# Order of the first weight split, an early activation, PSUM homes of the last batch's router steps, and a later unit matrix, in a decoder layer with 64 experts

### Which function is being tuned?

```python
x = layernorm(x + mhsa(norm(x)*ln_g + ln_b, Wq, bq, Wk, bk, Wv, bv, Wo, bo))   # 16 heads, causal
x = layernorm(x + mha(x, ctx, ctx))                                     # 16 heads, causal, no weights
logits = x.reshape(-1, 512) @ router_weight                             # 64 experts
topw, topi = top_k(softmax(logits), 8); topw /= topw.sum(-1)
# each expert takes up to 256 tokens of its choosers
h  = silu(xe @ gate_proj[e]) * (xe @ up_proj[e])                        # 512 -> 192
ye = h @ down_proj[e]                                                   # 192 -> 512
x = layernorm(x + sum over experts of weight * ye)
```

### Which lines change?

Wk's split stands ahead of the first turned chunk of x in the list. ScalarE runs one exponential on a column of zeros as its first instruction. For the last batch alone, the turned rows go to the pairs instead of `misc`, the four tiles' logits go to four column ranges of `misc` and are copied at once. In the expert phase the first expert's gather is issued before the unit matrix is made.

```diff
-    for i, pos in enumerate((-34.0, -33.0, -18.0, -8.5)):
+    for i, pos in enumerate((-180.0, -33.0, -18.0, -8.5)):
         put(pos, "w", i)
@@ MISC, PAIR_USES @@
-        ("turn", ..., "places", "suffix", "slot") and (s[0] != "slot" or s[2] == 0))}
+        ("turn", ..., "places", "suffix", "slot") and
+        (s[0] != "slot" or s[2] == 0) and (s[1] + 1 < B or not (s[0] == "x2T" or s[0] == "lg" and s[2])))}
-             ([s + (0,), s + (1,)] if s[0] in "ST" else [s + (0,)] if s[0] in ("projA", "back") else [])]
+             ([s + (0,), s + (1,)] if s[0] in "ST" else
+              [s + (0,)] if s[0] in ("projA", "back") or s[:2] == ("x2T", B - 1) else [])]
@@ releases @@
+            if kind == "x2T" and n == B - 1:
+                return logits_made, i + 1
...
+            if kind == "x2T":
+                return x2t_copied, n * NC_ + i + 1
@@ TensorE @@
                 elif kind == "x2T":
-                    bank = take_misc(step)
+                    bank = take_misc(step) if n + 1 < B else take_pair("x2T", n, i)[:, 0, :]
...
                 elif kind == "lg":
-                    bank = take_misc(step)
+                    lo, ends = (0, True) if n + 1 < B else (i * E, i == NT - 1)
+                    bank = misc if n + 1 == B and i else take_misc(step)
...
-                        last = nc.tensor.matmul(bank[:, 0:E], ...)
-                    last.then_inc(misc_filled, 1)
+                        last = nc.tensor.matmul(bank[:, lo:lo + E], ...)
+                    last.then_inc(misc_filled if ends else logits_made, 1)
@@ ScalarE @@
+            act.wait_ge(pool_ready, 1)
+            act.activation(first[:, :], zeros[:, 0:1], ACT.Exp)
+
             act.wait_ge(pool_ready, 3)
@@ VectorE, lg @@
-                    dve.tensor_copy(logit[:, i, :], misc[:, 0:E]).then_inc(logit_copied, 1)
+                    if n + 1 < B:
+                        dve.tensor_copy(logit[:, i, :], misc[:, 0:E]).then_inc(logit_copied, 1)
+                    elif i == NT - 1:
+                        dve.tensor_copy(logit[:, :, :].rearrange("p t e -> p (t e)"), misc[:, 0:NT * E]).then_inc(logit_copied, 1)
@@ GpSimd, expert phase @@
             pool.memset(power[:, :], -0.5)
-            pool.memset(ident[:, :], 0.0).then_inc(e_const, 1)
-            pool.wait_ge(e_const, 1)
-            pool.affine_select(out=ident[:, :], ...).then_inc(e_const, 1)
...
-            for e in range(AHEAD_X):
+            gather(0)
+            pool.memset(ident[:, :], 0.0).then_inc(e_const, 1)
+            pool.wait_ge(e_const, 1)
+            pool.affine_select(out=ident[:, :], ...).then_inc(e_const, 1)
+            for e in range(1, AHEAD_X):
                 gather(e)
```

More of the change, by code:

```diff
@@ L323 @@
 MISC = {s: n for n, s in enumerate(s for s in STEPS if s[0] in
-        ("turn", "denom", "k", "q", "xT", "v", "x2T", "lg", "places", "suffix", "slot") and (s[0] != "slot" or s[2] == 0))}
+        ("turn", "denom", "k", "q", "xT", "v", "x2T", "lg", "places", "suffix", "slot") and
+        (s[0] != "slot" or s[2] == 0) and (s[1] + 1 < B or not (s[0] == "x2T" or s[0] == "lg" and s[2])))}
 MISC_ORDER = list(MISC)
@@ L408, in attention_phase @@
         behind = sb("behind", [P, NT])
+        first = sb("first", [P, 1])
         tmp = [sb(f"tmp{i}", [P, S]) for i in range(2)]
@@ L490, in attention_phase @@
         logit_copied = sem("logit_copied")
+        logits_made = sem("logits_made")
+        x2t_turned = sem("x2t_turned")
         place_read = sem("place_read")
@@ L550, in misc_release @@
                 return slot_read, 1
-            return {"xT": xt_scaled, "v": v_ready, "x2T": x2t_copied, "lg": logit_copied, "suffix": suffix_copied}[kind], n * NC_ + i + 1
+            return {"xT": xt_scaled, "v": v_ready, "x2T": x2t_copied, "lg": logit_copied, "suffix": suffix_copied}[kind], (
+                n * NC_ + (1 if kind == "lg" and n == B - 1 else i + 1))
         def tmp_release(use):
@@ L979, in do @@
                 elif kind == "x2T":
-                    bank = take_misc(step)
+                    bank = take_misc(step) if n + 1 < B else take_pair("x2T", n, i)[:, 0, :]
                     pe.wait_ge(normed[2], n + 1)
-                    transposed(bank, [x1[n % 2][:, i, c * P:(c + 1) * P] for c in range(NC_)]).then_inc(misc_filled, 1)
+                    last = transposed(bank, [x1[n % 2][:, i, c * P:(c + 1) * P] for c in range(NC_)])
+                    last.then_inc(misc_filled if n + 1 < B else x2t_turned, 1)
                 elif kind == "lg":
-                    bank = take_misc(step)
+                    lo, ends = (0, True) if n + 1 < B else (i * E, i == NT - 1)
+                    bank = misc if n + 1 == B and i else take_misc(step)
                     if n == 0 and i == 0:
@@ L989, in do @@
                     for c in range(NC_):
-                        last = nc.tensor.matmul(bank[:, 0:E], turned[:, c * P:(c + 1) * P], wr_sb[:, c, :], start=(c == 0), stop=(c == NC_ - 1))
-                    last.then_inc(misc_filled, 1)
+                        last = nc.tensor.matmul(bank[:, lo:lo + E], turned[:, c * P:(c + 1) * P], wr_sb[:, c, :], start=(c == 0), stop=(c == NC_ - 1))
+                    last.then_inc(misc_filled if ends else logits_made, 1)
                 elif kind == "places":
@@ L1097, in do @@
                 elif kind == "x2T":
-                    wait_misc(act, step)
+                    if n + 1 < B:
+                        wait_misc(act, step)
+                    else:
+                        act.wait_ge(x2t_turned, i + 1)
                     wait_tmp(act, step)
-                    act.activation(tmp[TMP[step] % 2][:, :], misc[:, :], ACT.Copy).then_inc(x2t_copied, 1)
+                    act.activation(tmp[TMP[step] % 2][:, :], misc[:, :] if n + 1 < B else pair_of("x2T", n, i)[:, 0, :],
+                                   ACT.Copy).then_inc(x2t_copied, 1)
                 elif kind == "logits":
@@ L1250, in do @@
                 elif kind == "lg":
-                    wait_misc(dve, step)
+                    if n + 1 < B or i == NT - 1:
+                        wait_misc(dve, ("lg", n, i if n + 1 < B else 0))
                     if n and i == 0:
                         wait_misc(dve, ("places", n - 1, 0))
-                    dve.tensor_copy(logit[:, i, :], misc[:, 0:E]).then_inc(logit_copied, 1)
+                    if n + 1 < B:
+                        dve.tensor_copy(logit[:, i, :], misc[:, 0:E]).then_inc(logit_copied, 1)
+                    elif i == NT - 1:
+                        dve.tensor_copy(logit[:, :, :].rearrange("p t e -> p (t e)"), misc[:, 0:NT * E]).then_inc(logit_copied, 1)
                 elif kind == "logits":
@@ L1450, in _ @@
             pool.memset(power[:, :], -0.5)
-            pool.memset(ident[:, :], 0.0).then_inc(e_const, 1)
-            pool.wait_ge(e_const, 1)
-            pool.affine_select(out=ident[:, :], in_=ident[:, :], compare_op=ALU.not_equal, fill=1.0,
-                               base=0, pattern=[[-1, P]], channel_multiplier=1).then_inc(e_const, 1)
             def gather(e):
@@ L1470, in scatter @@
                                             y[e % 2][:, t, :], None, compute_op=ALU.add).then_inc(scattered[e % 2], 16)
-            for e in range(AHEAD_X):
+            gather(0)
+            pool.memset(ident[:, :], 0.0).then_inc(e_const, 1)
+            pool.wait_ge(e_const, 1)
+            pool.affine_select(out=ident[:, :], in_=ident[:, :], compare_op=ALU.not_equal, fill=1.0,
+                               base=0, pattern=[[-1, P]], channel_multiplier=1).then_inc(e_const, 1)
+            for e in range(1, AHEAD_X):
                 gather(e)
```

### Where does the old version spend its time?

One profiled execution on the slowest core, in us unless ns is written; L12 is line 12 of the kernel. 1 busy time (PEld: TensorE's weight loads), 2 busy tenths in 40 slices (PEclk: granted clock), 3 DMA queues, 4 the chain that ended last, 5 costly groups with the idle time before them and its releaser, 6 DMA issues. The chain is left out here.

```text
span 1366.5 us, 27307 instructions
## 1 busy us (share of the span) xinstructions
PE 1176.5 (86%) x10800; PEld 917.2 (67%) x10800; DVE 964.1 (71%) x1602; ACT 750.4 (55%) x1110; POOL 760.4 (56%) x767
## 2 busy tenths in 40 slices
PE   3988899899988989988887449999999999999940
PEld 2755566566655656746554349998999999999940
DVE  5566646887577884588864367888788787888825
ACT  3344444555335454354454117777778777787833
POOL 4023014263142773358567644787788887888735
PEclk9999899999999999999999569999999999999975
DMA  9514101031020301041410129999999999999777
GB/s 279 190 63 140 46 1 63 2 124 63 2 97 2 111 15 63 32 159 33 117 67 2 62 74 289 301 300 296 290 302 300 301 295 293 302 298 271 142 154 276
DMA packets 94605, 212.40 MB, mean 155 GB/s; under 512 B 16912, under 2 KB 28432, under 8 KB 92176
## 3 DMA queue, kind: packets, MB, share of 16 engines
q1 hardware_dynamic: 62736, 139.29, 30.4%
q0 software_dynamic: 31744, 71.37, 22.2%
HBM read 153.82 MB, written 56.80 MB: 154 GB/s over the span
## 5 line engine op out<-in xcount | busy, mean ns | idle before, releaser
L773 POOL TENSOR_SCALAR_AFFINE_SELECT p<-p 128x256 f32<-128x256 f32 x256 | 126.1, 512 | 319.4 <-ACT p L1068 316.5
L1469 POOL DMA_INDIRECT residual_sum<-y,slots x128 | 254.9, 1992 | 81.8 <-ACT y L1598 58.1
L1167 DVE TENSOR_REDUCE neg_max<-pair 128x2 f32<-128x1024 f32 (+3 forms) x256 | 195.4, 817 | 44.3 <-PE pair L903 43.1
L1510 PE MATMUL ps_gu<-exT_hi,gu_hi 128*128 128x256 f32 x768 | 223.0, 290 | 0.0
L1510 PE MATMUL ps_gu<-exT_hi,gu_lo 128*128 128x256 f32 x768 | 218.1, 284 | 0.0
L1510 PE MATMUL ps_gu<-exT_lo,gu_hi 128*128 128x256 f32 x768 | 217.9, 284 | 0.0
L1068 ACT ACTIVATE p<-pair 128x1024 f32<-128x1024 f32 (+1 forms) x192 | 158.7, 879 | 87.6 <-PE pair L925 86.1
L1461 POOL DMA_INDIRECT xe<-x_and_gates,slots x128 | 139.0, 1086 | 39.1 <-issue 21.2
L1510 PEld LDWEIGHTS ps_gu<-exT_hi,gu_hi 128*128 128x128 f32 x768 | 148.7, 194 | 0.0
L1510 PEld LDWEIGHTS ps_gu<-exT_lo,gu_hi 128*128 128x128 f32 x768 | 147.8, 192 | 0.0
L1510 PEld LDWEIGHTS ps_gu<-exT_hi,gu_lo 128*128 128x128 f32 x768 | 147.5, 192 | 0.0
(11 more groups left out here) (251 smaller groups left out, 2844.6 us busy)
## 6 DMA issues: line engine op xcount, KB each, us to landing
gu<-in_gate_up SPq DMA_DIRECT2D x16, 768.0 KB, 8.8
w_hi_vo<-wv_wo_halves SPq DMA_DIRECT2D x7, 1024.0 KB, 4.8
w_lo_vo<-wv_wo_halves SPq DMA_DIRECT2D x7, 1024.0 KB, 7.3
late_w_hi_k<-in_gate_up SPq DMA_DIRECT2D x8, 768.0 KB, 8.5
late_w_lo_k<-in_gate_up SPq DMA_DIRECT2D x8, 768.0 KB
late_w_hi_q<-in_gate_up SPq DMA_DIRECT2D x8, 768.0 KB, 8.6
late_w_lo_q<-in_gate_up SPq DMA_DIRECT2D x8, 768.0 KB, 8.7
late_w_hi_vo<-in_gate_up SPq DMA_DIRECT2D x8, 768.0 KB, 8.8
```

Of the source, the lines that this page charges most:

```text
L773: last = pool.affine_select(out=corner, in_=corner, compare_op=ALU.is_ge, fill=0.0, base=0, pattern=[[0, 2], [1, P]], channel_multiplier=-1)
L1167: last = dve.tensor_reduce(neg_max[n % 2][:, qi, heads(h)], pair_of("S", n, i, h)[:, :, at:at + width], AX.X, ALU.max, negate=True)
L1469: pool.indirect_dma_start(acc[e % 2], bass.IndirectOffsetOnAxis(ap=slots[:, e, t:t + 1], axis=0), y[e % 2][:, t, :], None, compute_op=ALU. ...
L1510: last = nc.tensor.matmul(dst, s, m, start=(n == 0), stop=(n == len(ops) - 1))
```

### How fast was the old version?

| | before |
|---|---|
| median of 3 runs | 1373.68 us (1371.27 to 1373.79) |
| profiled execution | 1368.33 us, span 1366.5 us |
| busy over the span | TensorE 86%, VectorE 71%, ScalarE 55%, GpSimd 56% |
| 40 to 80 us: TensorE busy | 19.15 and 18.97 us of each 20 us |
| 762 to 785 us: TensorE busy, granted clock | 13.21 of 23 us, 0.50 |
| 830 to 860 us: TensorE busy, DMA busy | 29.08 of 30 us, 1.01 |
| load of Wk: issued at, to landing | 4.11 us, 7.0 us |
| load of the token table issued at | 794.36 us |

### What was expected?

It took one chain of small steps, not throughput, to set the time at the start and between attention and experts. Terms -4.5, -3.5 and -0.6 sum to -8.6 us, perhaps -8 after small losses: 1365.6 us, between 1362 and 1370.5.

### What happened to the run time?

Run time went down by 0.79%.

| | before | after |
|---|---|---|
| median | 1373.74 us | 1362.12 us |
| ratio, 95% interval | | 0.9921 (0.9901 to 0.994) |
| profiled execution, its span | 1368.33, 1366.5 us | 1360.31, 1358.5 us |
| mean granted clock | 0.952 | 0.954 |
| busy: TensorE, VectorE, ScalarE, GpSimd | 86%, 71%, 55%, 56% | 86%, 71%, 55%, 56% |

A second comparison, with both kernels timed side by side on one chip, gave 1362.44 us against 1368.90 us, a ratio of 0.9954 (0.9934 to 0.9973). By the two ratios the change is worth 0.5 to 0.8%. The changed kernel's two medians differ by 0.3 us, those of the kernel before by 4.8 us.

The account below looks back on a forecast made before the run.

Parts of the forecast that it names:

- The start: Before attention: Wk split in ScalarE's idle time, product with Wk beginning near 21 us; Q, V and first scores 4.5 us earlier.
- The table load: At kernel start on ScalarE: the function table's load of 1.28 us falls into idle time, like Wk's 1.89 us there.
- Carried through attention: Attention, TensorE at 95% from 40 to 80 us: nearly all the earlier gain is let through, -4.5 us.
- The logits: Last batch's routing, four tiles: TensorE needs 4 x (1.1 + 1.97) = 12.3 us, one copy adds about 0.2; -3.5 us.
- With the later matching all behind it: After the last batch's logits: later matching follows them, token table still in time; part of the -3.5 us.
- The unit matrix: Start of the expert phase: making it after the first gather starts that gather 0.6 us sooner; -0.6 us.
- The rival: Expert loop, 64 rounds: another transfer order costs 0.2 us each (12.8 us), giving 1378 us; chance of slower 0.03.

### Why was the prediction right, and where its terms were off?

The forecast was 1365.6 us, 8.1 us faster, from three gains: 4.5 us at the start, 3.5 us at the last batch's logits, 0.6 us at the experts' unit matrix. The measured gain is 11.6 us in the first comparison and 6.5 us in the second. The main causes are two, each 5.3 us in the traces. One is at the start, where the first product with Wk began at 20.86 us instead of 26.17: almost all of it comes from splitting Wk before the turned x (with that alone, without the early exponential, 21.04 us). The other is that the last batch's four tiles go through three PSUM pairs and one shared bank of logits without waiting for each other: from the last normalized row to the logits 11.09 us instead of 16.41. 2.2 us of it are lost again where the attention phase hands over, and 1.4 come back from the late unit matrix: -5.3 - 5.3 + 2.2 - 1.4 = -9.8 us.

- **The start: 4.5 us forecast, 5.3 measured.** The reasoning was that Wk, in at 11 us, could be split in idle time, and that the first product would begin near 21 us. It was at 20.86. With the split alone put back it was at 23.85, the units from 152 to 653 us were 3.5 to 3.8 us later, and the kernel took 1366.76 us (ratio 0.9971).
- **The table load.** The forecast said that it too falls into idle time. It does, but beside the early split it is worth little: with the early exponential alone taken out the first product came 0.18 us later, since ScalarE then loaded its table at 11.16 us, still ahead of the first turned chunk. Without the early split it is worth more: with the split in its old place the first product came 2.32 us sooner than before. The Trainium skill, "ScalarE: Activation LUTs", section "What ACT_TABLE_LOAD costs", gives about 1.28 us for the load and 1.38 us for a drain, about 2.66 us for a switch of tables. The trace without the early exponential agrees on the load (1.28 us) and shows no such drain at this first load: the next activation began at 12.45 us, 0.01 us after the load ended.
- **Carried through attention: right.** Of the 5.3 us 5.0 stand at 152 us, 5.5 at 440 us and 5.8 at 653 us; at the last unit they are 4.4.
- **The logits: 3.5 us forecast, 5.3 measured.** This is the term that was mis-sized. The forecast held that TensorE needs 4 x (1.1 + 1.97) = 12.3 us: it added the spans of one tile alone, 1.09 us for the turn and 1.97 us for the products, as if they followed each other whole. (With 0.2 us for the copy that would be 3.8 us less than 16.27, not 3.5.) Back to back they overlap: a whole tile takes 2.46 us (760.55 to 763.01), and a tile of products alone 1.76 us (3.51 for two). The time in weight loads in the trace before, 0.72 and 1.78 us for a tile, would have given an estimate of 4 x 2.5 = 10 us, against 10.4 measured (756.95 to the end of the last product at 767.37) and 12.3 forecast.
- **"With the later matching all behind it": the step that failed.** The forecast held that everything after the logits moves up with them, and asked only whether the table of slots, which the token scatters fill, would be there in time. It was. But GpSimd issues the token scatters of the batch before at the same time, and its own end had been hidden behind the slots; with the slots written 5.7 us after the last scatter had ended, instead of 12.2, it came out last. Its first expert instruction was 8.16 us after its last scatter had ended, in each of the traces where it came last, and 2.44 us after the slots. With the last batch's rows and logits put back in one bank (1366.58 us, ratio 0.9971), +5.3 us at the logits became +3.05 at the hand-over. With four scatters moved sooner the gap fell to 0.27 us; the time, 1360.83 us (ratio 0.9913), is not clear of the changed kernel's.
- **The unit matrix: 0.6 us forecast, 1.4 measured.** The forecast counted the first gather's earlier start. From GpSimd's first instruction of the expert phase to the first high part of an expert's x it is 8.08 us, and 9.46 with the unit matrix alone put back in front. Only 0.38 us are the gather's earlier start. The rest: the subtraction on VectorE, which stretches a gather beside it from 0.96 to 2.4 us, no longer meets the second gather. The Trainium skill, "SBUF — State Buffer", section "SBUF: two separate sides", says that the port pair which VectorE and GpSimd share is an exclusive lock, also for a VectorE instruction with two SBUF inputs against a GpSimd instruction that reads SBUF. The subtraction has two such inputs, and the gather reads its slots there. By that rule a gather that starts 0.18 us into the 1.76 us subtraction would wait for the rest of it, an estimate of up to 1.6 us, and the trace agrees: 2.40 - 0.95 = 1.45 us.
- **The rival, that the expert loop loses 0.2 us a round (12.8 us): it did not come.** From the first to the 64th expert 484.2 us before, 486.1 and 484.1 us after, so at most 0.03 us a round.
- **The size of the total.** The forecast gain, 8.1 us, came near the mean of the two comparisons because three terms too small (8.6 us together, 12.0 measured) stood against a loss of 2.2 us that it did not see. That was luck, and so was the time's falling inside the range, by 0.12 us. The four terms that were traced give 9.8 us, and neither comparison gave that. Other stretches of the two traces differ from before by up to 2.7 us either way: half-clock stretches fall differently from execution to execution, and one lies in the last unit wherever that took 30.4 us instead of 26.2. How much of the difference between the two comparisons they explain was not measured.

### What carries over to other kernels?

When a chain is shortened, ask of every engine that joins at its end when it would be done by itself, its own end after the last transfer included: here GpSimd's made the hand-over 2.2 us later than the new end alone would have, and moving four of its issues into idle time took that gap away. Size steps that run back to back by the busier of their pipelines (here the weight loads), not by adding the spans of single ones. And of two cures for one wait, take each out alone, and know what each gives without the other: the early split alone brought the first product forward by 5.1 us, the early table load alone by 2.3, both by 5.3.

### What did the runs show of the hardware that was not expected?

- GpSimd reached the end of its program part 8.16 us after its last indirect DMA instruction had ended, the same in four kernels to 0.01 us (the changed one, and it with Wk's split, the unit matrix or the table load put back), though the last transfer had landed earlier: the load of the table waited for all the scatters and was issued at 788.54 us, and GpSimd came at 795.5. Where the slots were written 12.2 us after it, GpSimd followed them in 0.3 us.
- An indirect DMA instruction on GpSimd took about 0.95 us alone and 2.4 to 2.5 us beside a 128x1536 subtraction on VectorE with two SBUF inputs.
- TensorE's granted clock fell to 0.5, its lower level of 1.2 GHz, for a few us at places that differ between executions of one program; in the trace without the early exponential, stretches of it between 80 and 150 us (0.91 from 80 to 120, 0.50 from 140 to 150) went with a delay of 5.7 us at 152 us, kept to the end of attention.
